# Reordering the ScalarE and VectorE work of the expert stage: weight splits, token splits, gates and the first expert's result

### What does this kernel compute?

```python
xt = layernorm(x)                                   # 1250 x 512
logits = xt @ Wr + br                               # 8 experts
probs = softmax(logits);  G = max(probs);  idx = argmax(probs)
h1   = relu(einsum('nh,ehf->nef', xt, W1) + b1)
eo   = einsum('nef,efh->neh', h1, W2) + b2
x    = x + G[:, None] * eo[n, idx[n]]
```

### What does the change do?

On ScalarE `w_hi(1, 1)` moves ahead of `rows(1)`, and `w_hi(2, 0)` behind `rows(2)`; `gates(0)` goes with the other gates behind `w_hi(3, 0)`; `w_hi(2, 1)` is done at the end of e = 0 and not in e = 1; and `hidden(e + 1)` comes ahead of `x_hi(e + 2)`. On VectorE `split_w(1, 1)` moves ahead of `x_lo(1)`; `result(0)` moves from before `x_lo(2)` into the loop, behind `split_w(3, 0)`; `split_w(2, 1)` follows it; and `h_split(e + 1)` comes ahead of `x_lo(e + 2)`. No instruction is added or taken away.

```diff
--- before.py
+++ after.py
@@ -764,6 +764,8 @@
             def gates(e):
 
                 r = e % RX
+                if e == 0:
+                    a.wait_ge(sem("ld_xs0"), 16)
                 for j in range(2):
                     lg_x = xs[:, r, j, D + 3:ROW]
                     act(lg_x, lg_x, ACT.Exp, accum_out=gsum[:, r, j:j + 1]).then_inc(sem("gates_summed"), 1)
@@ -791,31 +793,27 @@
             x_hi(0)
             w_hi(1, 0)
             hidden(0)
+            w_hi(1, 1)
             rows(1)
-            w_hi(2, 0)
             x_hi(1)
             rows(2)
-            a.wait_ge(sem("ld_xs0"), 16)
-            gates(0)
-            w_hi(1, 1)
+            w_hi(2, 0)
             x_hi(2)
             for e in range(E1):
-                if e >= 1 and e + 2 < E1:
-                    x_hi(e + 2)
                 if e + 1 < E1:
                     hidden(e + 1)
                 if e == 0:
                     rows(3)
                     w_hi(3, 0)
-                    for i in range(1, 4):
+                    for i in range(4):
                         gates(i)
-                elif e + 3 < E1:
-                    if e == 1:
-                        w_hi(2, 1)
+                elif e + 2 < E1:
+                    x_hi(e + 2)
+                if e and e + 3 < E1:
                     w_hi(e + 3, 0)
                     rows(e + 3)
                     gates(e + 3)
-                if e >= 1 and e + 2 < E1:
+                if e + 2 < E1:
                     w_hi(e + 2, 1)
             n = a.value_load(nspill[0:1, 0:1], min_val=0, max_val=NO)
             with a.If(n > 0):
@@ -1306,24 +1304,20 @@
                                            xs[0:m, r, j, 0:D], ALU.mult, ALU.add).then_inc(sem("res_made"), 1)
 
             h_split(0)
+            split_w(1, 1)
             x_lo(1)
             split_w(2, 0)
-            result(0)
             x_lo(2)
-            split_w(1, 1)
             for e in range(E1):
-                if e >= 1 and e + 2 < E1:
-                    x_lo(e + 2)
                 if e + 1 < E1:
                     h_split(e + 1)
-                if e == 1:
-                    split_w(2, 1)
+                if e and e + 2 < E1:
+                    x_lo(e + 2)
                 if e + 3 < E1:
                     split_w(e + 3, 0)
-                if e >= 1:
-                    result(e)
-                    if e + 2 < E1:
-                        split_w(e + 2, 1)
+                result(e)
+                if e + 2 < E1:
+                    split_w(e + 2, 1)
             n = v.value_load(nspill[0:1, 0:1], min_val=0, max_val=NO)
             with v.If(n > 0):
```

### Where does the old version spend its time?

How to read it: one execution, slowest core, us unless ns; L and a number is a source line. 1 busy time by engine, 2 the same in 40 slices (tenths; PEclk the granted TensorE clock), 3 DMA queues, 4 the chain that set the end, 5 groups by cost and what they waited for, 6 DMA issues and landing times.

```text
span 558.8 us, 12125 instructions
## 1 busy us (share of the span) xinstructions
PE 499.0 (89%) x4635; PEld 371.2 (66%) x4636; DVE 472.7 (85%) x933; ACT 342.7 (61%) x663; POOL 68.3 (12%) x83
## 2 busy tenths in 40 slices
PE   1879999887589999999889999998999999999995
PEld 1757777765488888889777754543456686877662
DVE  7899999799899999996898947997687686997771
ACT  5365555567889999997456452334444457865830
POOL 3000000000000000000000020122423520321232
PEclk9989999999989999999999989999999999999999
DMA  6980000002001111100000039100001017966111
GB/s 173 360 290 2 1 2 1 2 4 95 3 1 50 54 74 60 54 3 2 1 0 2 1 112 392 43 1 1 2 11 50 38 64 261 389 242 220 61 53 52
DMA packets 25306, 45.14 MB, mean 81 GB/s; under 512 B 6961, under 2 KB 7205, under 8 KB 25248
## 3 DMA queue, kind: packets, MB, share of 16 engines
q1 hardware_dynamic: 23264, 39.16, 20.4%
q0 software_dynamic: 1952, 5.18, 2.5%
q10 hardware_dynamic: 32, 0.01, 0.0%
HBM read 33.23 MB, written 11.95 MB: 81 GB/s over the span
## 4 chain that ended last, share of the span: by engine, by line
DVE 41%; PE 37%; issue 10%; DMA 5%; ACT 4%; POOL 3%; ACTq 0%; POOLq 0%; DVEq 0%
PE bank L1390 7%; PE bank L1414 5%; PE bank L1457 4%; DVE work L1082 4%; DVE big L950 4%; PE bank L1780 4%; PE bank L1464 4%; PE bank L1561 3%; PE bank L1574 2%; DMA aux<-xperm_scratch 2%; DVE st L849 2%; PE bank L1368 2%; POOL row L489 2%; DVE rings L1082 2%; DMA out<-aux 2%
## 5 line engine op out<-in xcount | busy, mean ns | idle before, releaser
L950 DVE TENSOR_TENSOR big<-mid 128x1536 f16<-128x1536 f16 (+1 forms) x100 | 92.1, 978 | 0.0
L1457 PE MATMUL bank<-big 128*128 128x160 f16 x552 | 72.2, 248 | 4.1 <-DVE big L950 4.1
L1561 PE MATMUL bank<-big,work 128*128 128x130 f16 x1080 | 67.2, 224 | 8.4 <-DVE work L1082 8.4
L1561 PEld LDWEIGHTS bank<-big,work 128*128 128x128 f16 x1080 | 64.0, 100 | 10.5 <-DVE work L1082 4.9
L1457 PEld LDWEIGHTS bank<-big 128*128 128x128 f16 x552 | 51.7, 111 | 6.7 <-DVE big L950 6.3
L657 ACT ACTIVATE mid<-aux,small 128x1280 f16<-128x1280 f32 x36 | 47.4, 1349 | 0.7 <-DVE work L1082 0.4
L1574 PE MATMUL bank<-big,mid 128*128 128x260 f16 x400 | 47.1, 275 | 0.1
L1656 PE MATMUL bank<-mid 128*128 128x512 f16 x200 | 47.2, 378 | 0.0
L556 ACT ACTIVATE big<-bank 128x160 f32 x92 | 27.9, 304 | 26.5 <-PE bank L1464 25.2
L556 ACT ACTIVATE mid<-bank 128x160 f32 x92 | 27.8, 303 | 25.8 <-PE bank L1464 24.4
L1574 PEld LDWEIGHTS bank<-big,mid 128*128 128x128 f16 x400 | 38.2, 96 | 7.5 <-issue 0.3
(11 more groups left out here) (313 smaller groups left out, 1123.4 us busy)
## 6 DMA issues: line engine op xcount, KB each, us to landing
big<-in_L_ffn_W SPq DMA_DIRECT2D x10, 1024.0 KB, 14.0
mid<-in_L_ffn_W SPq DMA_DIRECT2D x6, 1024.0 KB, 15.1
xperm_scratch<-work SPq DMA_DIRECT2D x1, 5753.0 KB, 20.2
aux<-thr_scratch SPq DMA_DIRECT2D x8, 640.0 KB, 3.8
aux<-xperm_scratch SPq DMA_DIRECT2D x8, 523.0 KB, 4.5
row<-in_x SPq DMA_DIRECT2D x1, 2304.0 KB
aux<-in_L_gnn_Ws SPq DMA_DIRECT2D x4, 256.0 KB, 4.5
work<-in_L_gnn_W SPq DMA_DIRECT2D x1, 1024.0 KB, 14.5
```

Source lines behind the costliest of these rows:

```text
L950: return V.tensor_tensor(out.rearrange("p c (v two) -> p c v two", two=2), values.rearrange("p (v two) -> p v two", two=2).unsqueeze(1).to ...
L1457: mm(count_bank(base, k)[:, 0:RW], L_ring[:, slot, k * CH + j, :], R_ring[:, slot, k * CH + j, :], start=j == 0, stop=False)
L1561: ins = mm(acc_region(h, t), weighted[i % NC][:, t * P:(t + 1) * P], VP[:, s, part, h, :, :].rearrange("p b f -> p (b f)"), start=False, s ...
```

### How fast was the old version?

| what | value |
|---|---|
| time, median of 3 runs | 561.47 us (560.58, 564.27, 561.47) |
| the profiled execution: its own time | 560.58 us |
| the profiled execution: its span | 558.8 us |
| PE (matmul) busy | 499.0 us, 89% |
| DVE (VectorE) busy | 472.7 us, 85% |
| ACT (ScalarE) busy | 342.7 us, 61% |
| POOL (GpSimd) busy | 68.3 us, 12% |

### Faster or slower?

New time over old: 1.0098, so slower.

The changed kernel takes 567.86 us (median of 16 runs) beside 562.16 us of the kernel before (16 runs): a ratio of 1.0098, 95% interval 1.0075 to 1.0122, so about 5.5 us slower (5.7 us between the medians). The profiled execution took 565.49 us, its span is 563.7 us.

The account below looks back on a forecast made before the run. The prediction took TensorE as the bound, busy 14.00 of 14.00 and 13.00 of 13.00 us. Its terms, 6.0 for token_T(4) and 1.3 for further waits, summed to 7.3 us, giving 568.8 us, range 564.5 to 573.0.

Parts of the forecast that it names:

- The cause that it named: Ring slot of result(0): result(0) ending 11.5 us later makes rows(4) late, so token_T(4) comes 6.0 us later.
- TensorE is the bound, so the reorder can hardly give anything back and can only make it wait: In the stage that changes: TensorE busy 14.00 of 14.00 and 13.00 of 13.00 us, so reordering ScalarE and VectorE only adds waiting.
- result(0) ends near 488.7 us: On VectorE behind split_w(3, 0), ending at 485.8: plus 0.8 us delay and some 2.1 us for itself, 11.5 us later.
- Scatter and reload take 10 to 11 us from there: From the end of result(0) to rows(4): 10 to 11 us, against 9.1 for expert 1 and 14.9 for expert 0.
- token_T(4) comes 6.0 us later: On TensorE: rows(4) starts near 499.2 and ends near 500.7, so token_T(4) starts 6.0 us later than before.
- 1 to 1.5 us of further waits for m1: At m1: late rows(4) holds up w_hi(3, 1) and hidden(3), and x_lo stands behind h_split, 1 to 1.5 us.
- The rival: At the ring slot: reload back within some 5 us of result(0), time near 562 us; within 1% had chance 0.23.

### Why the prediction came out as it did

The forecast was 568.8 us, that is 7.3 us more than the 561.47 us of the kernel before; measured are 567.86 us. The cause that it named is the one that the runs showed, but its size was too large: the medians differ by 5.7 us and the stage by 5.2. That the two times lie within 1 us of each other is in part luck, as the kernel before took 562.16 us when it was run beside the changed one.

The main cause of the measured slowdown (567.86 against 562.16 us; ratio 1.0098, 1.0075 to 1.0122) is that result(0), the last step of the first expert, was moved 10.8 us back on VectorE (its end from 477.16 to 487.96 us). Its ring slot must be scattered to the output and filled with the tokens of expert 4 before TensorE can transpose them (token_T(4)), and there was only about 1 us of slack. The stage, from the first matmul of the experts to the start of the last VectorE operation, took 89.64 us before and 94.88 in the changed kernel. With result(0) put back early in the changed kernel it took 91.16 us (the whole kernel 1.0047 of before); with this one move made in the kernel before it took 94.33 us (1.0075), of which 1.64 us are a lowered clock of TensorE that the changed kernel does not have. With the scatter of this slot left out of the changed kernel the stage took 92.51 us.

- **TensorE is the bound, so the reorder can hardly give anything back and can only make it wait: right.** It was busy for 27.00 us out of 27.00 from 478 to 505 us before and for 23.00 us after. What came back, 0.9 us, is a wait at the transposes of expert 6 (token_T(6)), 0.76 us before and for a reload too; the delayed TensorE found those rows ready.
- **result(0) ends near 488.7 us: right, 487.96.** Of the 0.7 us between them, 0.3 are only that this trace reaches the stage earlier, at 462.32 and not 462.64 us; result(0) itself took 1.8 us and not 2.1, and the delay ahead of it, from the start of the stage, was 0.7 us and not 0.8.
- **Scatter and reload take 10 to 11 us from there: slightly too long, 9.8 us.** The forecast leaned away from expert 1's 9.1 towards expert 0's 14.9 us, but the scatter met few reads of weights: the DMA share from 490.5 to 493.5 us was 0.20.
- **token_T(4) comes 6.0 us later: the right term, mis-sized.** This is the step of the forecast that was off. It measured 4.70 us by the time of the trace and 5.02 us from the start of the stage. The difference is made up by the two terms above, result(0) 0.7 us and the reload 0.7 us too late in the forecast.
- **1 to 1.5 us of further waits for m1: right, 1.1 us, but not alone.** The multiplications by W1 of experts 4 and 6 (m1(4), m1(6)) started 0.5 us later each against the step ahead of them (0.4 us of it a recorded wait), and with x_lo put back ahead of h_split both losses were gone. The 0.9 us regained up to token_T(6) was left out of the sum. So 5.0 + 1.1 - 0.9 = 5.2 us of stage, against 7.3 forecast.
- **The rival, that the reload might be back within some 5 us of result(0): false.** In the changed kernel scatter and reload together took 9.8. With the scatter left out the reload alone was done 3.7 us after result(0) (490.52 to 494.26), and the wait at token_T(4) went.

Named but not placed: the forecast put x_lo behind h_split among the further waits, yet its largest wait stood in parallel to the main one. VectorE did x_lo(3) only behind split_w(3, 0), result(0), split_w(2, 1) and h_split(2), and m1(3) waited for it for 2.3 us. That wait costs next to nothing as long as rows(4) is later: with x_lo ahead of h_split again it fell to 0.3 us, the next one grew from 1.7 to 3.4, and token_T(4) came only 0.3 us earlier. The stage stayed at 94.95 us, but by two effects that cancel: 1.57 us were lost to a lowered clock after the 3.4 us wait, and the losses of m1(4) and m1(6) were gone. The wait for x_lo(3) does cost where rows(4) is in time (2.2 us when the scatter was left out). About 0.7 us more go to the new place of w_hi(1, 1), by which token_T(1) starts 0.67 us later; in the changed kernel they are on the way to result(0) as well, so they are within the 5.0 us at token_T(4) and not beside them. The parts therefore don't add up: result(0) late alone costs 4.69 us (3.05 without the loss to the clock), all the rest without it 1.52 us, both together 5.24.

### What carries over to other kernels?

When a ring of buffers is refilled behind a store, the last step on a buffer has a deadline that no engine's busy share shows: count back from the next reader through load, store completion and store issue (here 9.8 us), and move nothing ahead of that step unless the slack covers it. Where two late chains meet at the same engine, curing the shorter one brings little at that place until the longer one is cured. Here it also turned two waits of TensorE, 2.3 and 1.7 us, into one of 3.4 us, after which the granted clock fell and 1.57 us were lost.

### What did the runs show of the hardware?

- **The clock after a wait.** With one wait of 3.7 us of TensorE ahead of the transposes, twelve 512-column matmuls took 4.12 us instead of 2.76. The granted clock was 0.57 over 3 us: 0.50, the level of 1.2 GHz, from 503.5 to 506.5 us, and then 1.00, the level of 2.4 GHz. In the slow part the weight loads of successive matmuls started every 0.43 us. A wait of 3.4 us was followed by 0.64 and 0.67, and 1.57 us were lost. The changed kernel waited 2.3 us and, after 4.4 us of matmuls, 1.7 us, and its clock stayed at 1.00. Each of these is one trace. The Trainium skill, page "TensorE: Matmul & The Clock Gate", section "What's actually happening", has it that the throttled state is the default and that activity releases it, with two levels only. Its section "Wait — 56ns, not 53.3ns?" gives 426.7 ns from start to start for 512 columns at 1.2 GHz; the 0.43 us of the trace agree.
- **A scatter issued during a weight split.** GpSimd's scatter instruction takes 0.92 to 1.00 us in most places; where it is issued during split_w on VectorE (two SBUF inputs, 128 x 2048) it ends 0.8 to 1.2 us after the split does (21 places in the six traces). In one place, in the kernel with x_lo ahead again, a scatter issued 0.03 us after such a split took 0.92 us all the same. Both kinds, in the changed kernel:

```profile
511.42 0.98 POOL L473 DMA_INDIRECT out<-aux  x1 [11.28 <-DVE aux L1303]
...
512.27 2.29 DVE L1181 SCALAR_TENSOR_TENSOR big<-mid,big 128x2048 f16<-128x2048 f32 x1 [1.64 <-ACT big L712]
...
512.71 2.65 POOL L473 DMA_INDIRECT out<-aux  x1 [0.30 <-issue]
```

  In the changed kernel put(0) was one of these (2.55 us, behind the start of split_w(2, 1) at 487.89), so some 1.5 us of the 9.8 are this, an estimate from 2.55 against 0.92 to 1.00. Where only result(0) was late, no split ran beside put(0): its scatters took 1.00 and 0.94 us, and the reload was issued 4.1 us after result(0) and not 6.1; but the reload itself then took 5.3 us and not 3.8, so the whole came to 9.4. The Trainium skill, page "SBUF — State Buffer", section "SBUF: two separate sides", says that VectorE and GpSimd share a pair of ports by an exclusive lock, and that a VectorE operation in a two-port mode keeps GpSimd from writing the descriptors of its DMAs meanwhile. The delays up to the end of the split fit that; no run here shows whether these splits use such a mode, or moved the split alone, so it is not shown that the lock is the cause.
